# A decoder layer on eight cores: TensorE side products spread over the loop's slots, Sign passes moved behind the decays, another order of the prologue, and the last two quantizations in smaller parts

### Which function is being tuned?

```python
x = layernorm(x + mamba(x))                   # over blocks of 128 or 256 tokens, causal
x = layernorm(x + xattn(x, ctx))              # x times softmax(q k^T) of a context of 256 rows
x = layernorm(x + bitlinear(silu(bitlinear(x, W1)), W2))

def mamba(x):
    hs, gate = split(x @ Win.T)               # 512 each
    hs = silu(causal_conv4(hs) + bconv)
    dt_in, Bm, Cm = split(hs @ Wx.T)          # 128, 16, 16
    dt = softplus(dt_in @ Wdt.T + bdt)
    # for each of 512 channels and 16 states, along the tokens:
    #   h[t] = exp(A * dt[t]) * h[t-1] + dt[t] * Bm[t] * hs[t];  y[t] = sum_n h[t, n] * Cm[t, n]
    y = (y + hs * D) * silu(gate)
    return y @ Wout.T

def bitlinear(x, w):                          # rows of x to 8 bits, w to -1, 0, 1
    s = 127 / max(|x| of the row); return (round(x * s) / s) @ ternary(w).T
```

### Which lines change?

- The gate product is cut from two matmuls of 512 columns into four of 256, in slots 5 to 8 (before 3 and 4); the transposes of u of chunks 1 and 2 go from slot 2 to slot 4; query and key, and the two halves of the energy, get a slot each (9 and 10, 12 and 13, before 7 and 9); the first sums of y begin in slot 9 (before 7); other small products move by one to five slots.
- The two Sign passes over the first weight matrix leave slots 21 and 26 and run after the last decays; those over the second one go behind the read of the last zT, and behind silu. Three of the four scalings of the second weight matrix on GpSimd go behind the loop.
- In the prologue the last quarter of the B and C product runs after the dt products and the transposes of u of chunk 0 ahead of that of B and C. The prefix factor is taken from the rows of B and C and put into the identity matrix that the diagonals of B are built from; the first diagonals are built from PSUM. GpSimd builds the diagonals ahead of u of chunks 1 and 2.
- x is quantized, transposed and read in two halves, and the up product runs with the halves of x outside. h is quantized, transposed and read in three parts (2, 3 and 3 blocks) in place of two (5 and 3).
- The matmuls without a purpose in the result (`fill`) go from 10 and 12 to 9 and 11.

```diff
...
-H_BLOCKS = [(0, 5), (5, 8)]
+H_PARTS = [(0, 2), (2, 5), (5, 8)]
+H_ORDER = (0, 2, 1)
+H_ON_ACT = 2
+UP_PIECES = 2
...
+    ["proj3", "dt3", "q2T2"],
+    ["dt1", "q2T1"],
+    ["bcR", "qT1"],
     ["dt0", "gate", "energy", "wsum2", "vT", "acc1"],
-    ["dt2", "uT1", "qk", "wsum1", "uT2", "attT", "zT0", "zT1", "wg", "zT2", "zT3", "qT", "down"],
+    ["dt2", "uT1", "qk", "wsum1", "uT2", "attT", "zT0", "zT1", "wg", "zT2", "zT3", "qT0", "down"],
...
-Y_SLOTS = [7, 8, 9, 10, 11, 11, 12, 12, 16, 16, 17, 17, 18, 18, 19, 20, 23, 23, 24, 24, 25, 25, 26, 27, 30, 30, 31, 31, 32, 33,
+Y_SLOTS = [9, 9, 10, 10, 11, 11, 12, 12, 16, 16, 17, 17, 18, 18, 19, 20, 23, 23, 24, 24, 25, 25, 26, 27, 30, 30, 31, 31, 32, 33,
            34, 35]
 Y_AT = {s: [step for step in range(STEPS) if Y_SLOTS[step] == s] for s in SLOTS}
 
-PE_AT = {"acc": STEPS + 1, "uT1": 2, "gate": {3: 0, 4: 1}, "qk": 7, "energy": 9, "wsum1": 10, "uT2": 14,
-         "wsum2": 17, "attT": {19: 0, 20: 1}, "add_x": 22, "zT": {22: 0, 24: 1, 30: 2}, "add_z": {24: 0, 26: 1, 32: 2}, "wg": 26}
-ACT_AT = {"uT1": 3, "gate": 5, "w1_abs": 7, "qk": 8, "uT2": 15, "zT": {22: 0, 24: 1, 31: 2}, "ex": 13, "attT": 20,
-          "w2_abs": {12: 0, 16: 1}, "w1_sign": {21: 0, 26: 1}, "wg": 27}
-DVE_AT = {"g2": 6, "energy": 10, "w_mean": {11: 0, 18: 1}, "w_inverse": {12: 0, 19: 1}, "srec": 14,
-          "z": {13: 0, 20: 1, 27: 2}}
-POOL_AT = {"u3": 6, "diag_srec": 14, "G": 20, "w1_scale": {13: 0, 15: 1, 17: 2, 18: 3}, "w2_scale": {24: 0, 26: 1, 28: 2}}
+PE_AT = {"acc": STEPS + 1, "uT1": 4, "gate": {5: 0, 6: 1, 7: 2, 8: 3}, "qk": {9: 0, 10: 1}, "energy": {12: 0, 13: 1},
+         "wsum1": 11, "uT2": 15, "wsum2": 18, "attT": {19: 0, 20: 1}, "add_x": 22, "zT": {23: 0, 24: 1, 30: 2},
+         "add_z": {25: 0, 28: 1, 32: 2}, "wg": 29}
+ACT_AT = {"uT1": 5, "gate": 9, "w1_abs": 7, "qk": 11, "uT2": 18, "zT": {24: 0, 25: 1}, "ex": 16, "attT": 21,
+          "w2_abs": {13: 0, 16: 1}}
+DVE_AT = {"g2": 10, "energy": 14, "w_mean": {12: 0, 19: 1}, "w_inverse": {13: 0, 20: 1}, "srec": 17,
+          "z": {13: 0, 21: 1, 28: 2}}
+POOL_AT = {"u12": 5, "u3": 6, "diag_srec": 18, "G": 25, "w1_scale": {14: 0, 15: 1, 17: 2, 19: 3}, "w2_scale": {22: 0}}
...
+FILL = {"first": 4, "acc": 9, "up": 11}
 
...
-            return banks[(step + 1) % RING]
+            return banks[step % RING]
...
 
-            def gate(k):
-
-                if k == 0:
+            def gate(i):
+
+                half, k = divmod(i, HK)
+                if i == 0:
                     pe.wait_ge(ld["wing"], 16)
                     wait_free(pe, "gate")
-                mm = nc.tensor.matmul(bank("gate"), xT[:, k, M:T], wing[:, k, :], start=(k == 0), stop=(k == HK - 1))
-                if k == HK - 1:
+                span = slice(half * DI // 2, (half + 1) * DI // 2)
+                mm = nc.tensor.matmul(bank("gate")[:, span], xT[:, k, M:T], wing[:, k, span], start=(k == 0),
+                                      stop=(k == HK - 1), skip_group_check=True)
+                if i == 2 * HK - 1:
                     mm.then_inc(full("gate"), 1)
 
...
-            for i in range(DC - 2, DC):
-                bc_input(i)
+            bc_input(2)
             for c in range(DC):
                 dt_proj(c)
+            bc_input(3)
+            u_transpose(0)
             bc_transpose()
-            u_transpose(0)
...
+            for k in range(HK):
+                q_transpose(k)
+            for k in range(HK):
+                up(k)
             fill("up")
-            for half in range(2):
-                q2_transpose(half)
-            for half in range(2):
-                down(half)
+            for part in H_ORDER:
+                q2_transpose(part)
+            for part in range(len(H_PARTS)):
+                down(part)
 
...
-                    sign_weights(0, ACT_AT["w1_sign"][s])
                 if s in ACT_AT["zT"]:
                     read_z(ACT_AT["zT"][s])
-                if s == ACT_AT["wg"]:
-                    read_wg()
+            read_wg()
+            read_z(2)
+            sign_weights(0, 0)
+            read_vT()
+            sign_weights(0, 1)
             nc.scalar.preload_act_table_set("abs_reciprocal_sqrt_and_small")
-            read_vT()
+            read_z(DC - 1)
             sign_weights(1, 0)
-            read_z(DC - 1)
             square_acc()
             second_rstd()
             nc.scalar.preload_act_table_set("silu_and_others")
+            for i in range(UP_PIECES):
+                up_silu(i)
             sign_weights(1, 1)
-            for half in range(2):
-                up_silu(half)
-            scale_h()
...
@@ -917,6 +928,11 @@
                 pool.wait_ge(ident_ready, 1)
                 nc.gpsimd.tensor_tensor(ident2[:, :], ident[:, 0:HALF], ident[:, HALF:P], ALU.add).then_inc(ident2_ready, 1)
                 nc.gpsimd.tensor_copy(identb[:, :], ident[:, :]).then_inc(ident_ready, 1)
+                pool.wait_ge(ident2_ready, 1)
+                pool.wait_ge(ld["vec"], 16)
+                nc.gpsimd.tensor_copy(ident2p[:, 1, :], ident2[:, :])
+                nc.gpsimd.tensor_scalar(ident2p[:, 0, :], ident2[:, :], vec[:, V_PREFIX:V_PREFIX + 1], 1.0, ALU.mult,
+                                        ALU.mult).then_inc(ident2_ready, 1)
 
             def taps3():
...
             def B_diagonals():
 
-                pool.wait_ge(ident2_ready, 1)
-                pool.wait_ge(diag_low_ready, 1)
+                pool.wait_ge(ident2_ready, 2)
+                wait_read(pool, "bcT")
                 for pair in range(LOW_PAIRS, PAIRS):
+                    if pair == POOL_AT["u12"]:
+                        dt_times_hs(1)
+                        dt_times_hs(2)
                     n = slice(2 * pair, 2 * pair + 2)
-                    nc.gpsimd.tensor_tensor(diag_B[:, :, n, :],
-                                            ident2[:, :].unsqueeze(1).unsqueeze(1).to_broadcast([P, 2, 2, HALF]),
+                    nc.gpsimd.tensor_tensor(diag_B[:, :, n, :], ident2p[:, :, :].unsqueeze(2).to_broadcast([P, 2, 2, HALF]),
                                             bc[:, :, n].unsqueeze(3).to_broadcast([P, 2, 2, HALF]),
                                             ALU.mult).then_inc(diag_high_ready, 1)
...
-                pool.wait_ge(hmax0_ready, 1)
-                nc.gpsimd.tensor_scalar(hfloor[:, :], hmax2[:, 0:1], EPS, 1.0 / 127.0, ALU.max,
+                pool.wait_ge(hmaxes_ready, 1)
+                nc.gpsimd.tensor_scalar(hfloor[:, :], hmaxes[:, 0:1], EPS, 1.0 / 127.0, ALU.max,
                                         ALU.mult).then_inc(hfloor_ready, 1)
 
             constants()
             identities()
...
             skip_diagonals()
-            dt_times_hs(1)
-            dt_times_hs(2)
             B_diagonals()
             for s in SLOTS:
...
                     scale_weights(1, POOL_AT["w2_scale"][s])
-            scale_weights(1, SCALE_PIECES - 1)
+            for i in range(len(POOL_AT["w2_scale"]), SCALE_PIECES):
...
             def read_bc_rows():
 
                 wait_full(dve, "bcR")
-                nc.vector.tensor_scalar(bc_rows[:, 0:M], bank("bcR")[0:BC_ROWS, 0:M], vec[0:BC_ROWS, V_PREFIX:V_PREFIX + 1], None,
-                                        ALU.mult)
-                nc.vector.tensor_copy(bc_rows[:, M:T], bank("bcR")[0:BC_ROWS, M:T]).then_inc(read("bcR"), 1)
+                nc.vector.tensor_copy(bc_rows[:, :], bank("bcR")[0:BC_ROWS, 0:T]).then_inc(read("bcR"), 1)
+
+            def first_B_diagonals():
+
+                n = 2 * LOW_PAIRS
+                dve.wait_ge(ident2_ready, 2)
+                wait_full(dve, "bcT")
+                nc.vector.tensor_tensor(diag_B[:, :, 0:n, :], ident2p[:, :, :].unsqueeze(2).to_broadcast([P, 2, n, HALF]),
+                                        bank("bcT")[:, 0:2 * BC_ROWS].rearrange("p (h r) -> p h r", h=2)[:, :, 0:n].unsqueeze(
+                                            3).to_broadcast([P, 2, n, HALF]), ALU.mult).then_inc(diag_low_ready, 1)
 
             def read_bcT():
-                wait_full(dve, "bcT")
                 nc.vector.tensor_copy(bc[:, :, :].rearrange("p h r -> p (h r)"),
                                       bank("bcT")[:, 0:2 * BC_ROWS]).then_inc(read("bcT"), 1)
-                wait_read(dve, "bcT")
-
-            def first_B_diagonals():
-
-                n = 2 * LOW_PAIRS
-                nc.vector.tensor_tensor(diag_B[:, :, 0:n, :], ident2[:, :].unsqueeze(1).unsqueeze(1).to_broadcast([P, 2, n, HALF]),
-                                        bc[:, :, 0:n].unsqueeze(3).to_broadcast([P, 2, n, HALF]),
-                                        ALU.mult).then_inc(diag_low_ready, 1)
 
             def abs_w1(i):
...
-                nc.vector.tensor_scalar(qv[:, :], bank("acc1")[:, 0:H], qscale[:, 0:1], ROUND16, ALU.mult,
-                                        ALU.add).then_inc(q_ready, 1)
-                link(nc.vector.reciprocal(astep[:, :], qscale[:, :]))
```

(125 more changed lines are left out.)

64 lines of the change are left out of this document (25 added, 39 removed).

### Where does the old version spend its time?

One profiled execution on the slowest core, in us unless ns is written; L12 is line 12 of the kernel. 1 busy time (PEld: TensorE's weight loads), 2 busy tenths in 40 slices (PEclk: granted clock), 3 DMA queues, 4 the chain that ended last, 5 costly groups with the idle time before them and its releaser, 6 DMA issues.

```text
span 77.4 us, 1637 instructions; the slowest of 8 cores (76.7 to 77.6 us)
## 1 busy us (share of the span) xinstructions
PE 66.9 (86%) x588; PEld 49.4 (64%) x588; DVE 55.1 (71%) x88; ACT 56.5 (73%) x122; POOL 41.5 (54%) x73
## 2 busy tenths in 40 slices
PE   3999969998999999999799999999898959798500
PEld 3998724474675478798579878897786834243300
DVE  1010894766593799999999999996999717856360
ACT  1546575489978599999999559999998414973910
POOL 5100586037994734954579999998589900010000
PEclk9999999999999999999999999999999999999985
DMA  0899999601599993000000000000000000000001
GB/s 1 199 254 197 212 176 376 256 21 30 79 306 263 321 290 147 1 0 0 8 4 0 13 0 0 0 0 0 8 0 0 0 0 0 0 0 0 0 0 68
DMA packets 3063, 6.24 MB, mean 81 GB/s; under 512 B 480, under 2 KB 1776, under 8 KB 2928
## 3 DMA queue, kind: packets, MB, share of 16 engines
q1 hardware_dynamic: 2768, 5.97, 28.0%
q10 hardware_dynamic: 288, 0.18, 0.8%
HBM read 6.01 MB, written 0.14 MB: 80 GB/s over the span
## 4 chain that ended last, share of the span: by engine, by line
PE 57%; ACT 22%; DVE 11%; issue 4%; POOL 3%; DVEq 0%; ACTq 0%; POOLq 0%
PE psum L460 18%; ACT decay L791 9%; PE psum L331 6%; PE psum L523 5%; PE psum L339 4%; POOL conv L931 3%; PE psum L348 3%; DVE h L1146 2%; PE psum L403 2%; PE psum L571 2%; DVE hmax L1209 2%; ACT L889 2%; PE psum L358 1%; PE psum L543 1%; PE psum L427 1%
## 5 line engine op out<-in xcount | busy, mean ns | idle before, releaser
L1146 DVE TENSOR_TENSOR_SCAN h<-decay,psum 128x512 f32<-128x512 f32 x31 | 35.9, 1204 | 4.1 <-PE psum L460 4.1
L969 POOL TENSOR_TENSOR hc<-h,Cb 128x256 f32<-128x256 f32 x31 | 22.4, 729 | 8.9 <-DVE h L1146 7.0
L791 ACT ACTIVATE decay<-dt,negA 128x255 f32<-128x255 f32 x64 | 27.1, 504 | 0.0
L460 PE MATMUL psum<-diag_B,uT 64*128 64x128 f32 x256 | 23.9, 292 | 1.9 <-DVE h L1146 0.4
L460 PEld LDWEIGHTS psum<-diag_B,uT 64*128 64x128 f32 x256 | 18.4, 187 | 6.5 <-issue 3.9
L523 PE MATMUL psum<-ident,hc 64*128 64x64 f32 x128 | 7.8, 229 | 0.0
L523 PEld LDWEIGHTS psum<-ident,hc 64*128 64x128 f32 x128 | 6.2, 142 | 1.3 <-issue 0.3
L1054 DVE SCALAR_TENSOR_TENSOR conv<-psum,vec,conv 128x255 f32<-128x255 f32 (+2 forms) x9 | 4.2, 481 | 2.8 <-ACT conv L695 2.6
L536 PE MATMUL psum<-ones,identb 128*128 128x512 bf16 x26 | 6.1, 379 | 0.0
L331 PE MATMUL psum<-ones 128*128 128x128 f32 x20 | 4.6, 429 | 1.2 <-DVE ones L1046 1.2
L331 PEld LDWEIGHTS psum<-ones 128*128 128x128 f32 x20 | 4.3, 331 | 1.2 <-DVE ones L1046 1.2
(11 more groups left out here) (137 smaller groups left out, 101.8 us busy)
## 6 DMA issues: line engine op xcount, KB each, us to landing
w1f<-in_w SPq DMA_DIRECT2D x2, 512.0 KB, 9.5
w2f<-in_w SPq DMA_DIRECT2D x1, 1024.0 KB, 11.9
Cb<-c_rows SPq DMA_DIRECT2D x1, 768.0 KB, 8.1
wing<-in_wing SPq DMA_DIRECT2D x1, 512.0 KB, 10.1
win<-in_win SPq DMA_DIRECT2D x3, 128.0 KB, 4.2
woutT<-in_woutT SPq DMA_DIRECT2D x1, 384.0 KB, 12.0
xT<-in_xT SPq DMA_DIRECT2D x1, 256.0 KB, 3.9
wx<-in_wx SPq DMA_DIRECT2D x1, 256.0 KB, 6.7
```

Of the source, the lines that this page charges most:

```text
L460: return lambda half: nc.tensor.matmul(terms[:, :, half * M + r * HALF:half * M + (r + 1) * HALF], uT[rows, c, half, :], diag_B[rows, half ...
L791: a = nc.scalar.activation(decay[:, step % DECAY_RING, j, 1:T], dt[:, c, 1:T], ACT.Exp, scale=negA[:, i:i + 1])
L969: nc.gpsimd.tensor_tensor(hc[:, step % HC_RING, :, :], h[:, step % H_RING, :, M:T], Cb[:, n:n + 2, :], ALU.mult).then_inc(hc_ready, 1)
L1146: nc.vector.tensor_tensor_scan(h[:, step % H_RING, :, :].rearrange("p j t -> p (j t)"), decay[:, step % DECAY_RING, :, :].rearrange("p j t ...
```

### How long did it take before?

| what | value |
|---|---|
| time, median of 3 runs | 79.75 us (79.55 to 82.05) |
| the profiled execution: its own time | 79.38 us |
| the profiled execution: span of the slowest core | 77.6 us (cores 76.7 to 77.6) |
| busy: TensorE / weight loads / VectorE / ScalarE / GpSimd | 86% / 64% / 71% / 73% / 54% of the span |
| VectorE: 31 scans of 128x512 | 35.9 us, 1204 ns each, 4.1 us idle before them |
| first scan starts / last scan ends | 20.55 us / 61.33 us |
| ScalarE: 64 decays | 27.1 us, 504 ns each |
| tail behind the last scan | to 77.6 us |
| granted clock of TensorE | 0.98 to 1.00 on all cores |

### Faster or slower?

Run time went up by 8.6%.

The changed kernel takes 86.56 us (85.97 to 86.96, 4 runs) against 79.70 us (79.55 to 82.05, 4 runs) for the kernel before on the same chip; the ratio is 1.086 (95% interval 1.078 to 1.095). In a few executions of these kernels, the one of 82.05 us among them, cores show a lower clock and take some us longer; the ratios leave most of these out.

A forecast was written before the change was run, and what follows sets the result against it. The prediction took VectorE to bound the loop, with only its gaps to be won. Loop 1.1, prologue 0.2 and tail 0.45 sum to 1.75 us, so 79.75 becomes 78.0 us, range 76.9 to 79.2.

The forecast's parts named there:

- the term for new gaps in the loop: Loop, slots 5 to 13: each holds about one scan's length of TensorE work, so 0.6 us of new gaps was deducted.
- VectorE bounds the loop, only its gaps can be won: Loop: most scans run back to back on VectorE; three large gaps, together 2.31 us, could be won.
- The first gap: Loop, VectorE idle for TensorE's input terms behind transposes of u and the gate product: 1.22 us, taken as won.
- the second (0.48): Loop, VectorE idle for TensorE's input terms behind transposes of u and the gate product: 0.48 us, counted as gained.
- 1.1 for the loop: Loop: gains less new gaps came to 1.4 us, counted as 1.1 us for waits that could not be placed.
- The gap near 54 us: Late in the loop, VectorE idle for TensorE's input terms, 0.61 us: half won, counted as 0.3 us.
- Prologue, 0.2 us: Before the loop: dt less delayed by the B and C product, first diagonals later but perhaps shorter; 0.2 us gained.
- Tail, 0.45 us: After the loop: Sign pass no longer ahead of silu, 0.15 us; h in three parts overlapping read and transposes, 0.3 us.
- The strongest way to the other side: C rows stored about 1.9 us later delay GpSimd; sums of y hold TensorE and scans some 2 us: 80.0 us, no gain.
- The Sign passes behind the decays should fit: ScalarE: claimed to have room for these passes once they are out of the loop; no size given.

### Why was the prediction wrong?

The prediction was 78.0 us, a gain of 1.75; measured were 86.56 us, a loss of 6.9. The step that failed is the term for new gaps in the loop: the prediction allowed 0.6 us for them, and one wait made gaps of 4.86 and 1.67 us. The main cause is one number in a slot table that the prediction did not look at: GpSimd's diagonals of 1/sum of the softmax (`diag_srec`) moved from slot 14 to slot 18, while the transposes on TensorE that need them stayed in slot 19. With that number alone put back to 15, the changed kernel took 81.06 us in place of 86.56; with that number alone moved to 18, the kernel before took 87.61 us in place of 79.5.

The mechanism. A slot is a numbered place in the program of each engine, not a moment. GpSimd's slot 18 begins with the product by C for scan 18, so it comes after that scan. TensorE runs ahead of the scans: at its slot 19 it has completed the terms up to step 18, and VectorE was then at scan 17. A result made in GpSimd's slot 18 and needed in TensorE's slot 19 therefore makes TensorE wait until every term it has written is used up. It stood for 3.7 us, and the scans, which need its next terms, stood for 4.86 and 1.67 us. Two parts can be told apart. With 14 useless matmuls in place of the idle time the clock stayed at 1.0 and the time fell by 2.7 us (2.3 when each time is set against that of the kernel before on the same chip): that is the part of the lower clock (0.50, 1.2 GHz), at which eight matmuls of the input terms took 1.17 in place of 0.67 us. Taking the wait away as well, by the diagonals in slot 15, saved 2.8 us more. With the transposes moved two slots later TensorE still stood for 2.1 us, the clock fell on seven of eight cores, and the time was 84.28 us.

The traces give the same split without the scatter of the start. From the start of the first scan to the end of the last operation (y_out):

| kernel | us, eight cores of the profiled execution |
|---|---|
| before | 54.9 on all |
| changed | 60.8 to 61.8 (slowest core 61.8) |
| changed, 14 useless matmuls in the wait | 59.2 on all |
| changed, diagonals of 1/sum in slot 15 | 56.0 on all |

So on the slowest core the lower clock took 2.6 us, the wait 3.2, and all the rest of the change 1.1.

Why the number was moved can be read from the diff. The gate product and the energy share a PSUM bank; the gate in four pieces ends in slot 8 and is read by VectorE in slot 10 (before 6), so the energy goes to slots 12 and 13, its maximum to 14, the exponential to 16, the reciprocal to 17, and the diagonals to 18. Every link of the chain moved but the last, the transposes. That this is the reason is read from the tables, not shown by a run. The kernel before had little to spare there: its diagonals were ready 0.18 us before TensorE took them.

Point by point:

- "VectorE bounds the loop, only its gaps can be won": held as a reading of the kernel before, and it was the blind spot. I priced the gaps that the change closes, and for new ones took an allowance of 0.6 us from TensorE's busy time per slot. That is the term that failed: crowding cost 1.15 us in three gaps, twice what was allowed, and the large gaps came from a wait between engines, which had no term at all.
- The first gap (1.22 us) is won, and the second (0.48): right. New gaps of 0.53, 0.36 and 0.26 us (1.15 together) came in slots 9 to 12, in place of the 0.6 that I allowed. At scan 14 the changed kernel was 0.70 us ahead; the sum had 1.1 for the loop.
- The gap near 54 us half won (0.3): wrong, and of the other sign. From scan 20 to the last z the changed kernel lost 1.4 us more. TensorE stood 0.40 us in slot 29 for G, a matrix of the attention that GpSimd made later than before (slot 25 in place of 20), and did the product with it, 1.1 us, there; and the last z (the gate product) waited 1.33 us for TensorE in place of 0.59. With G four and its product three slots earlier (and the diagonals of 1/sum early) the gap moved to scan 26 (1.06 us) and undisturbed cores gained 0.2 us, so what this stretch would need stays open.
- Prologue, 0.2 us: none. dt started 0.4 us earlier, but the first diagonals started 0.50 us later and took 0.46 us less, and the first scan started at 20.55 us in both (19.7 to 20.6 us over the eight cores before, 19.7 to 20.8 after). The shorter time of the diagonals goes with two things that changed together: one input now in PSUM, and no GpSimd product beside it. The Trainium skill ("SBUF — State Buffer", "SBUF: two separate sides") says that a VectorE operation with two SBUF inputs and a GpSimd operation that reads SBUF exclude each other on a shared port pair; the rows fit that (before, GpSimd multiplied from 16.94 to 18.35 us, into the 0.88 us from 17.75; after, it was idle there), but no run separates the two.
- Tail, 0.45 us: right in size. From the last z to the end it took 13.16 us before and 12.73 after, 0.43 less; of it 0.14 lies ahead of silu (I had 0.15) and 0.29 behind it (0.3).
- The strongest way to the other side, the C rows stored later, with 80.0 us: wrong cause. GpSimd waited 0.16 us for them on the slowest core, where it had waited 1.24 before, and the first nine scans ran without a gap. With the diagonals of 1/sum in slot 15 it waited 2.1 us for them on the slowest core, the first nine scans still ran without a gap, and 5.5 of the 6.9 us were gone.
- "The Sign passes behind the decays should fit": no run tests them alone. ScalarE has three of the four at 64.5, 67.2 and 70.5 us, and only the last lies between the last z and the sum of squares that follows; this starts 0.04 us behind VectorE's maximum, as it did before.

Of the 6.9 us, 5.5 (5.8 by the traces) are so shown to hang on one slot number. Some 1.1 to 1.5 us remain when it is mended, and they are located (gaps of 0.38 and 0.36 us at scans 19 and 20, the last slots, the wait before the last z) but not explained by a run.

### What carries over to other kernels?

When a schedule is kept as slot tables, check every producer and consumer pair that crosses engines in which either moved, and translate slots into times first: how far is each engine ahead or behind at that slot? An engine that runs ahead must never wait for something that its own late consumers release; that empties the buffers between them. And an allowance for "new gaps" taken from busy time bounds only crowding, not waits: the row to ask for is when the input of each waiting instruction was ready, here 0.18 us before its use.

### What did the runs show of the hardware?

- With the transposes two slots later, a stand of TensorE of 2.1 us was followed by a granted clock of 0.50 on one core and of 1.00 on another in the same execution (spans 82.3 and 79.5 us). Over 8 cores the time of the slowest counts.
- With the diagonals of 1/sum in slot 15 and G in slot 21, TensorE of all eight cores stood for 0.56 or 0.57 us at the same place, and the clock fell to 0.50 on core 0 at 42.6 us, fell on core 5 too, and stayed on the other six. Core 0 took 58.7 us from the first scan to y_out, the six 55.8. So the length of the stand alone did not decide it: in these traces it cost some cores up to 2.9 us and others no clock at all.
- A slow phase adds to the wait that it follows. With the transposes two slots later, TensorE did 22 matmuls in 4 us at 0.50, where another core did 50 in the same window at 1.00. In the changed kernel, where all waited for TensorE, the gap that the wait had made (4.86 us) got a second one behind it (1.67 us, or 0.36 us with the clock kept).
- Matmuls of no use in a wait of 3.7 us, on the critical engine, made the kernel faster by 2.7 us.
